# Edges of a graph layer ranked in four column chunks, three of them beside the scatter, with ScalarE counting 30 of 50 blocks

### What is the reference?

```
in_deg  = minimum(segment_sum(ones, dst), 511)
out_deg = minimum(segment_sum(ones, src), 511)
edge_proj = edge_attr @ W_sum + b_sum                 # edge_attr is 200000 x 128
sum3d = segment_sum(edge_proj, src, num_segments=6250)
x = x + z_in[in_deg] + z_out[out_deg] + sigmoid(centralities @ W_cent + b_cent)
      + sigmoid(voronoi @ W_vor + b_vor) + sum3d
```

### What does the change do?

Counting: `sort_dve` gets an optional argument `signs`. With it, VectorE counts only blocks 0 to 19 (SIGN_FROM = 20). ScalarE computes sign(hi - b + 0.5) over all columns for b = 20 to 50, with the sum of each partition (31 instructions); half the difference of neighbouring sums is the count of a block. It begins as soon as `hi_src` is there. The counting instructions now wait for the one two before, not for themselves, and this holds for the `dst` sort in section two as well.

Ranking: the call of `rank_edges` leaves section one. In section two VectorE first ranks the columns in four chunks of 6, 14, 14 and 15 loop passes (192, 448, 448 and 480 columns), each over all 50 blocks, with four buffers for masks (in `XT`) and for sums (in the four PSUM banks of `pqkv`); the second operand of the running sum is a zeroed PSUM bank. After each block the last sum is copied back to `first_src` for the next chunk. Only afterwards comes the `dst` sort. GpSimd waits for chunk 0 before it stages the first half, and for each next chunk where its scatter reaches it. SP issues the first two ring loads ahead of the weights.

```diff
-    def sort_dve(dve, ch, tools, hi, width, tab_b, tab_s, first2, base=None):
+    def sort_dve(dve, ch, tools, hi, width, tab_b, tab_s, first2, base=None, signs=None):
...
-        with dve.Fori(0, NT // 2) as i:
-            ch.enter(i, 2)
+        block_counted = sem("block_counted")
+
+        def count_block(b, u):
+            if not isinstance(b, int) or b >= 2:
+                at(dve, block_counted, b - 1, passed["dve"])
+            dve.tensor_scalar(mask[:, u * EC:(u + 1) * EC], hi[:], iota_f[:, bass.ds(b, 1)], 0.0,
+                              ALU.is_equal, ALU.add, accum_out=cnt[:, bass.ds(b, 1)]).then_inc(block_counted, 1)
...
+        if signs:
+            sums, signs_summed = signs
+            rest = cnt[:, SIGN_FROM:NT]
+            dve.wait_ge(signs_summed, NT + 1 - SIGN_FROM)
+            ch.step(dve.tensor_tensor(rest, sums[:, SIGN_FROM:NT], sums[:, SIGN_FROM + 1:NT + 1], ALU.subtract))
+            ch.step(dve.tensor_scalar(rest, rest, 0.5, None, ALU.mult))
...
-            sort_dve(dve, ch, src_tools, hi_src, W1, win1_b, win1_s, first_src, win1_base)
-            rank_edges(dve, ch, hi_src, first_src, mask, rank, pos_f, pos_src)
+            sort_dve(dve, ch, src_tools, hi_src, W1, win1_b, win1_s, first_src, win1_base, (sign_sums, signs_summed))
+
+        @block.scalar
+        def _(act):
+            act.wait_ge(hi_ready, 1)
+
+            def sum_signs(b, u):
+                if not isinstance(b, int) or b >= SIGN_FROM + 2:
+                    at(act, signs_summed, b - SIGN_FROM - 1, passed["act"])
+                act.activation(signs[:, u * EC:(u + 1) * EC], hi_src[:], ACT.Sign, bias=above[:, bass.ds(b, 1)],
+                               accum_out=sign_sums[:, bass.ds(b, 1)]).then_inc(signs_summed, 1)
...
+        CHUNKS = ((0, 6), (6, 20), (20, 34), (34, EC // (2 * HC)))
+        masks = XT[:, 6 * EC:7 * EC].bitcast(BF16).rearrange("p (m c) -> p m c", m=4)
...
+            def next_chunk(k):
+                pool.wait_ge(ranked, k + 2)
+                stage_half(CHUNKS[k + 1][0], 0)
+
+            pool.wait_ge(ranked, 1)
             stage_half(0, 0)
-            with pool.Fori(0, LOOPS) as i:
-                scatter_half(i, 0, lambda: stage_half(i, 1))
-                scatter_half(i, 1, lambda: stage_half(i + 1, 0))
+            for k, (lo, hi) in enumerate(CHUNKS):
+                with pool.Fori(lo, hi - 1) as i:
+                    scatter_half(i, 0, lambda: stage_half(i, 1))
+                    scatter_half(i, 1, lambda: stage_half(i + 1, 0))
+                if hi <= LOOPS:
+                    scatter_half(hi - 1, 0, lambda: stage_half(hi - 1, 1))
+                    scatter_half(hi - 1, 1, lambda: next_chunk(k))
...
+                def mask_block(b, u):
+                    if not isinstance(b, int) or base + b - 3 > 0:
+                        at(dve, placed, b + (base - 3), passed["dve"])
+                    dve.tensor_scalar(masks[:, u, 0:n], hi_src[:, lo:lo + n], iota_f[:, bass.ds(b, 1)], None, ALU.is_equal).then_inc(masked, 1)
+
+                def scan_block(b, u):
+                    at(dve, masked, b + (base + 1), passed["dve"])
+                    if not isinstance(b, int) or base + b - 3 > 0:
+                        at(dve, carried, b + (base - 3), passed["dve"])
+                    dve.tensor_tensor_scan(pqkv[:, u, 0:n], masks[:, u, 0:n], pctx[:, 0, 0:n], first_src[:, bass.ds(b, 1)],
+                                           ALU.add, ALU.bypass).then_inc(scanned, 1)
+
+                def place_block(b, u):
+                    at(dve, scanned, b + (base + 1), passed["dve"])
+                    if not isinstance(b, int) or base + b > 0:
+                        at(dve, placed, b + base, passed["dve"])
+                    dve.copy_predicated(out, masks[:, u, 0:n].bitcast(U16), pqkv[:, u, 0:n]).then_inc(placed, 1)
+                    dve.tensor_copy(first_src[:, bass.ds(b, 1)], pqkv[:, u, n - 1:n]).then_inc(carried, 1)
+
+                def block(b, u):
+                    if not isinstance(b, int) or b < NT - 2:
+                        mask_block(b + 2, (u + 2) % 4)
+                    if not isinstance(b, int) or b < NT - 1:
+                        scan_block(b + 1, (u + 1) % 4)
+                    place_block(b, u)
...
+                dve.tensor_copy(pos_src[:, lo:lo + n], out).then_inc(ranked, 1)
...
+            dve.memset(pctx[:, 0, :], 0.0).then_inc(zeroed, 1)
+            dve.wait_ge(zeroed, 1)
+            for k in range(len(CHUNKS)):
+                rank_chunk(k)
+            dve.wait_ge(ranked, len(CHUNKS))
             sort_dve(dve, ch, dst_tools, hi_dst, W2, win2_b, win2_s, first_dst)
```

More of the change, by code:

```diff
@@ L38 @@
 MAGIC = 12582912.0
+SIGN_FROM = 20
 EPS = 1e-5
@@ L192, in sort_dve @@
         nw = tab_b.shape[1]
-        with dve.Fori(0, NT // 2) as i:
-            ch.enter(i, 2)
-            for u in range(2):
[L196 to L199, removed]
+        block_counted = sem("block_counted")
[4 more added lines that the diff above has]
+                              ALU.is_equal, ALU.add, accum_out=cnt[:, bass.ds(b, 1)]).then_inc(block_counted, 1)
+        for b in range(2):
+            count_block(b, b)
+        counted_here = SIGN_FROM if signs else NT
+        with dve.Fori(1, counted_here // 2) as i:
+            for u in range(2):
+                count_block(i * 2 + u, u)
+        dve.wait_ge(block_counted, counted_here)
+        if signs:
[4 more added lines that the diff above has]
+            ch.step(dve.tensor_scalar(rest, rest, 0.5, None, ALU.mult))
         ch.step(dve.tensor_copy(tot[:], cnt[:]))
@@ L273, in program @@
     win_f = XT[:, 4 * EC:4 * EC + NW2]
+    pos_f = XT[:, 2 * EC:3 * EC]
     s01 = ExitStack()
@@ L276, in program @@
     pos_src = sbuf(s01, "pos_src", [Q, EC], I32)
+    first_src = sbuf(s01, "first_src", [Q, NT])
     first_dst = sbuf(s01, "first_dst", [Q, NT])
@@ L288, in program @@
         dst_f = XT[:, 1 * EC:2 * EC]
-        pos_f = XT[:, 2 * EC:3 * EC]
         rank = XT[:, 3 * EC:4 * EC]
         mask = sbuf(ctx, "mask", [Q, 2 * EC], BF16)
+        signs = sbuf(ctx, "signs", [Q, 2 * EC], BF16)
+        sign_sums = sbuf(ctx, "sign_sums", [Q, 64])
+        above = sbuf(ctx, "above", [128, 64])
         free_i = sbuf(ctx, "free_i", [128, 128], I32)
@@ L303, in program @@
         first = sbuf(ctx, "first", [Q, NT])
-        first_src = sbuf(ctx, "first_src", [Q, NT])
         col = sbuf(ctx, "col", [64, 8])
@@ L317, in program @@
         counted, summed, pads_set = sem("counted"), sem("summed"), sem("pads_set")
+        hi_ready, signs_summed = sem("hi_ready"), sem("signs_summed")
         src_tools = (mask, cnt, tot, first, col, col_i, cum, row, win_f, ps, counted, summed)
@@ L370, in _ @@
             ch.step(dve.tensor_scalar(blockdiag[:], fblk_f[:], small[:, 1:2], None, ALU.is_equal))
+            ch.step(dve.tensor_scalar(above[:], iota_f[:, 0:64], -1.0, 0.5, ALU.mult, ALU.add))
             ch.step(dve.tensor_copy(win_f[:], win_i[:]))
@@ L381, in _ @@
                 ch.step(dve.tensor_scalar(hi[:], rank[:], MAGIC, -MAGIC, ALU.add, ALU.add))
+                if word == 0:
+                    dve.sem_inc(hi_ready)
                 ch.step(dve.scalar_tensor_tensor(out=lo[:], in0=hi[:], scalar=-float(P), in1=keys[:],
@@ L392, in _ @@
             ch.step(dve.tensor_copy(unsorted[:], ps[0:1, 3, 0:1]))
-            sort_dve(dve, ch, src_tools, hi_src, W1, win1_b, win1_s, first_src, win1_base)
-            rank_edges(dve, ch, hi_src, first_src, mask, rank, pos_f, pos_src)
+            sort_dve(dve, ch, src_tools, hi_src, W1, win1_b, win1_s, first_src, win1_base, (sign_sums, signs_summed))
[7 more added lines that the diff above has]
+                               accum_out=sign_sums[:, bass.ds(b, 1)]).then_inc(signs_summed, 1)
+            for u in range(2):
+                sum_signs(SIGN_FROM + u, u)
+            with act.Fori(1, (NT - SIGN_FROM) // 2) as i:
+                for u in range(2):
+                    sum_signs(i * 2 + (SIGN_FROM + u), u)
+            sum_signs(NT, 0)
         @block.tensor
@@ L471, in program @@
         half_staged = sem("half_staged")
+        zeroed, masked, scanned, placed, carried, ranked = (sem(s) for s in ("zeroed", "masked", "scanned", "placed", "carried", "ranked"))
         onehot_ready, counted_to = sem("onehot_ready"), sem("counted_to")
@@ L489, in _, with load @@
         def _(sp):
+            def load(i, h, n):
+                sp.dma_start(ring4[:, h, 0:n, 0:ED], attr[:, bass.ds((2 * i + h) * HC, n), :]).then_inc(ring_in[h], 16)
+            for h in range(2):
+                load(0, h, HC)
             sp.dma_start(w_qkv[:].rearrange("p (k n) -> p k n", k=2), a["L0_mix_Wqkv"].rearrange("(k p) n -> p k n", p=128)).then_inc(mix_w_in, 16)
@@ L500, in _ @@
                     sp.dma_start(nvec[:, j * NT:(j + 1) * NT], a[name].rearrange("(t p) a -> p (t a)", p=P)).then_inc(weights_in, 16)
[L502 to L506, removed]
```

(18 more changed lines are left out.)

### What did one profiled run look like?

The page is one execution under the profiler, slowest core; times in us unless marked ns, Lnnn a source line. Parts: engine busy times, 40 slices in busy tenths (PEclk is TensorE's granted clock), DMA queues, the critical chain, the costliest instruction groups (busy, mean ns, idle before and its releaser), DMA issues. The chain is left out here.

```text
span 7651.7 us, 94951 instructions
## 1 busy us (share of the span) xinstructions
PE 3976.6 (52%) x18034; PEld 3067.9 (40%) x18035; DVE 3494.0 (46%) x6616; ACT 690.7 (9%) x1705; POOL 3770.9 (49%) x4068
## 2 busy tenths in 40 slices
PE   0005664566300488728936666666666566415980
PEld 0004553344100488617824444444444344214770
DVE  8889999522310266651134444444444242631112
ACT  0000001122100000002210000000000012212220
POOL 0027777777777673000037777777777500043016
PEclk9999999997555699859956676677677589657995
DMA  1013333333333577400023333333333500112113
GB/s 45 0 46 101 101 105 100 96 103 100 100 100 104 173 251 235 146 0 0 0 72 104 104 105 103 103 104 104 104 103 104 85 5 0 52 41 63 63 56 100
DMA packets 406511, 665.78 MB, mean 87 GB/s; under 512 B 230847, under 2 KB 260719, under 8 KB 393799
## 3 DMA queue, kind: packets, MB, share of 16 engines
q0 software_dynamic: 172768, 374.98, 17.3%
q1 hardware_dynamic: 233703, 290.37, 13.7%
HBM read 518.80 MB, written 145.91 MB: 87 GB/s over the span
## 5 line engine op out<-in xcount | busy, mean ns | idle before, releaser
L1394 POOL DMA_INDIRECT rows<-xn_rows,pw_in x1664 | 1610.5, 968 | 523.4 <-issue 490.5
L532 POOL DMA_INDIRECT rows_by_src<-ring,stage x1563 | 1515.7, 970 | 483.8 <-issue 462.9
L1527 PE MATMUL pg<-rows,hot 128*125 128x256 f32 x3328 | 1272.8, 535 | 786.7 <-DMA rows<-xn_rows,pw_in 389.4
L1527 PEld LDWEIGHTS pg<-rows,hot 128*125 128x125 f32 x3328 | 824.6, 266 | 1224.3 <-issue 1085.4
L993 PE MATMUL pw<-hot,win 128*128 128x125 f32 x3968 | 502.0, 294 | 685.0 <-DVE hot L948 577.7
L993 PEld LDWEIGHTS pw<-hot,win 128*128 128x128 f32 x3968 | 497.1, 210 | 690.4 <-issue 690.4
L1412 DVE TENSOR_TENSOR agg<-agg,pg 125x256 f32 x832 | 349.1, 420 | 715.8 <-PE pg L1527 702.1
L1453 DVE TENSOR_TENSOR hot<-ids,pw_in 128x250 f32<-128x250 int32 x832 | 345.5, 416 | 549.0 <-issue 507.9
L948 DVE SCALAR_TENSOR_TENSOR hot<-win,win_base,iota_f 128x1000 f32<-128x1000 f32 x248 | 322.2, 1300 | 567.1 <-issue 567.1
L705 PE MATMUL phist<-hi,lo 128*125 128x50 bf16 x3136 | 413.9, 281 | 219.4 <-DVE hi L555 219.4
L705 PEld LDWEIGHTS phist<-hi,lo 128*125 128x125 bf16 x3136 | 370.5, 222 | 264.1 <-issue 257.1
(11 more groups left out here) (404 smaller groups left out, 6179.9 us busy)
## 6 DMA issues: line engine op xcount, KB each, us to landing
win<-rows_by_src SPq DMA_DIRECT2D x248, 516.0 KB, 4.8
ring<-in_edge_attr SPq DMA_DIRECT2D x97, 1024.0 KB
rows<-xn_rows,pw_in POOLq DMA_INDIRECT x1664, 2.8
rows_by_src<-ring,stage POOLq DMA_INDIRECT x1563
XT<-moe_rows SPq DMA_DIRECT2D x56, 256.0 KB, 2.6
moe_results<-XT POOLq DMA_DIRECT2D x56, 256.0 KB, 2.4
pw_in<-pairs_by_dst SPq DMA_DIRECT2D x832, 2.0 KB
e_w<-in_L_ffn_W SPq DMA_DIRECT2D x16, 512.0 KB
```

Source lines behind the costliest of these rows:

```text
L532: pool.indirect_dma_start(rows_d, bass.IndirectOffsetOnAxis(ap=stage[:, h * HC + j:h * HC + j + 1].bitcast(U32), axis=0), ring4[:, h, j, : ...
L1394: pool.indirect_dma_start(rows[:, (2 * (s % RU) + r) * D:(2 * (s % RU) + r + 1) * D], None, xn2_d, bass.IndirectOffsetOnAxis(ap=pw_in[:, s ...
L1527: mm = pe.matmul(pg[0:P, s % 4, 0:D], hot[:, ((s % 4) * 2 + r) * P:((s % 4) * 2 + r + 1) * P], rows[:, (2 * (s % RU) + r) * D:(2 * (s % RU ...
```

### How fast was the old version?

| | us |
|---|---|
| median of 3 runs | 7661.86 |
| the 3 runs | 7650.2, 7663.13, 7661.86 |
| profiled execution, its own time | 7653.44 |
| profiled execution, span | 7651.7 |
| GpSimd busy / VectorE busy / TensorE busy | 3770.9 / 3494.0 / 3976.6 |
| mean granted TensorE clock, share of full speed | 0.787 |

### What was expected?

GpSimd's scatter was taken to bound section two. Counting gives 73.6 us, ranking and the ring's wait less chunk 0 298.2, contention takes 3: 369 off 7653.4 is 7284, given as 7289 for the runs; range 7262 to 7350.

### Did it help?

Run time went down by 5.1%.

The changed kernel takes 7271.93 us, median of 4 runs (7270.59 to 7278.94), against 7662.49 before (4 runs); the ratio is 0.9494, 95% interval 0.9478 to 0.9511. It is 390.6 us faster. Forecast were 7289 (7262 to 7350), so the direction, the bound and the range held, and the gain came out some 17 us larger.

What follows compares the result with a forecast made beforehand.

Steps and rivals of the forecast that it cites:

- Bound and path: Whole path is count, rank, ring load, scatter; in section two GpSimd's scatter is the bound, 2035.4 us as before.
- Counting: Section one: VectorE counts 20 blocks at 1.93 us, ScalarE 31 instructions at 1.60; both end at 64.4, 73.6 us gained.
- Removal of waits: Counting loops: waits that look at the instruction before the last leave no gap, saving 0.40 us each.
- Ranking, the mis-sized term: Section two: ranking in four chunks takes 430 us together, 72 of them in chunk 0, against 337 for the old ranking.
- I take one gap a block: Ranking price: adds 0.145 us to each block, the smallest gap seen in the old loop; 192 columns then take 1.44 us.
- VectorE's room: End of section two: VectorE ends at 2152, GpSimd's last scatter at 2187, so 35 us of the old 400 are left.
- the rival to which I gave 27%: VectorE becomes the bound of section two once chunks 1 to 3 take over 35 us more; 7314 to 7373 us; 27%.
- Contention: Scatter beside chunks 1 to 3: VectorE's masks, 44 us wholly in SBUF, slow GpSimd by 3 us.
- The rival in which masks hold GpSimd: Scatter stands still for each mask in chunks 1 to 3, 44 us of masks: 7330 us; chance 5%.
- TensorE's clock: Windows: with less idle time before them the chip grants 0.80, and 56 us come back: 7345 us; chance 3%.
- The other rivals: Scatter in effect waits for all four chunks, 7647 us, 3%; running sum and copy on PSUM take three times as long, 7761, 2%.
- Behind section two: All after section two: nothing changes there, it only comes 369 us earlier.

Runs made afterwards that it cites:

- first_chunk_15: Changed kernel with chunks of 15, 15, 15 and 4 passes in place of 6, 14, 14 and 15: 7312.50 us, ratio 0.9558.
- the 95 and the 195 us of the two runs: Changed kernel, ranking again after all four chunks: chunk 1 (about 95 us more VectorE work) 7260.56 us; chunks 2 and 3 (about 195 more) 7330.73 us.
- all_chunks_first: Changed kernel, but GpSimd waits for all four ranked chunks before its first staging: 7557.78 us, ratio 0.9874.
- changed_again: The changed kernel unedited, timed again on another chip beside the kernel before: 7264.74 us, ratio 0.9498.
- vector_195_more: Changed kernel with chunks 2 and 3 ranked once more after all four, about 195 us more of VectorE: 7330.73 us, ratio 0.9593.

### Why was the prediction right?

**Bound and path.** Right. The scatter's chain sets the end of section two: moving its start by 49 us moves the time by 48 to 53 (first_chunk_15), and 95 us more on VectorE move nothing.

**Counting.** Line 200 was forecast at 65.1 and its successor stands at 62.65. VectorE's block is 1.77 us, not 1.93, as the accumulator's read lies inside the overlap; so VectorE was done 1.5 us before ScalarE, which now sets the end. On ScalarE two terms were off and nearly cancel: the instruction takes 1585 ns, not 1513, but they start 1.58 us apart, with the 185 ns of the accumulator's read wholly overlapped, against my 1.60. Its table was loaded at the start of the kernel, at 0.86, not behind `hi_src`.

The Trainium skill (ScalarE: Activation LUTs, "What ACT_TABLE_LOAD costs") has 280 + 0.833 ns a column where the bias is a pointer. That is an estimate of 1586 ns for 1568 columns, and the trace's 1585 agree.

**Removal of waits.** Right, and a little more than said: 0.50 us an instruction against the 0.40 of the gap, as the overlap of 0.08 comes back too.

**Ranking, the mis-sized term.** I put 430 us, 72 of them in chunk 0. Measured are 347 (73.3 to 420.0) and 52. The three linear prices held within 9% for the sum (192 columns 615 ns against 565, 448 columns 1144 against 1108) and 2% for the copy (361 and 642 against 368 and 652); the mask was 18 and 11% under what it took (212 and 289 against 258 and 323). What failed is the step "I take one gap a block": there is none, and each of the four instructions overlaps its neighbour, which I had as the lower end (337 in all, 49 in chunk 0). The earlier trace rows had shown it for waits built in the same way, and I should have gone by them. That step is 20 of the 23 us by which staging came earlier than forecast.

**VectorE's room.** Forecast 35 us, measured 108 by the same sum: VectorE ended 91 us earlier than forecast, 83 of them by this same error, and GpSimd 18 earlier. The sum itself is 10 us short, as it takes the last scatter for the end of the section, which comes 11.5 us behind it and needs only 1.5 behind VectorE. So the rival to which I gave 27% decides some 118 us on, between the 95 and the 195 us of the two runs.

**Contention.** 3 us taken, 5 at most shown; the other 3 of the profile's 8 were not the change's. The rival in which masks hold GpSimd falls, but running sums with both inputs in SBUF do hold it, for some 92 us.

**TensorE's clock.** This rival falls: in the windows the granted clock was 0.90, against 0.89, and TensorE was busy for 496 of 615 us there, against 497 of 611, though it had sat idle for 284 us ahead of them and not 578:

```profile
2190.00:2805.00 615.00, 496.16 (x3960) 490.95 (x3961) 376.23 (x495) 0.00 (x0) 283.57 (x251) 0.90 0.74 234
```

**The other rivals** fall too: all_chunks_first shows what a scatter that waits would give, and the sums and copies on PSUM cost at most 9% more than the linear prices, not three times as much.

**Behind section two.** Forecast as unchanged, 5.7 us more in the profile. In the thirteen profiles this stretch took 5069.6 to 5097.8 us without order (5084.2 before, 5087.2 in changed_again), so it can't be put down to the change. A part of it goes with TensorE's granted clock in the windows: SP's 248 window loads took 589.0 us at 0.91 (vector_195_more), 595.1 at 0.90 (the change), 598.3 at 0.89 (before) and 602.0 at 0.88 (changed_again). What sets that clock, and where the rest comes from, stays open, and so does a fine reading of any difference under some 15 us between single profiles.

### What carries over to other kernels?

When one engine's long stream waits for another's preparation, hand over the smallest piece that feeds it until the next one is ready, and do the rest beside it; then ask how much of that piece is work and how much the queue's own time, since here, below 1 us a block in a register-driven loop, a smaller piece bought nothing until the loop was written out. Waits that look back one round instead of at the last instruction gave 0.5 us an instruction here. And the running sum's second operand in PSUM, not in SBUF, was worth some 90 us while GpSimd was the bound.

### What did the runs show of the hardware that was not expected?

- An operand that the operation ignores still counts: with the mask as second input the running sum took the same time on VectorE (1032 ns in the mean against 1028), and a scatter beside it 1.825 us against 1.272.
- A block of four short VectorE instructions and five waits took 0.99 us in a loop with registers, and 0.69 written out with constants, while the first few written-out ones came at 0.47.
- ScalarE's read of the accumulator, 185 ns, cost nothing: the next activation started while it ran.
